# A two-layer gated block on one core: three of four token groups of the first mixture computed as sorted units with their own expert's weights

### Which function is being tuned?

```python
def _L0_ffn_ref(X, ...):               # 8 experts, D_FF = 256, the two largest
    ...
    h2 = rmsnorm(X, norm2_w).reshape(B * S, d)
    logits = h2 @ router_w
    probs = jax.nn.softmax(logits, axis=-1)
    topw, topi = jax.lax.top_k(probs, 2)
    topw = jax.nn.softmax(topw, axis=-1)
    combine = jnp.sum(jax.nn.one_hot(topi, 8) * topw[..., None], axis=1)
    shared = swiglu(h2, sh_gate, sh_up, sh_down)
    gate = jnp.einsum('td,edf->etf', h2, e_gate)
    up = jnp.einsum('td,edf->etf', h2, e_up)
    eout = jnp.einsum('etf,efd->etd', jax.nn.silu(gate) * up, e_down)
    return X + shared + jnp.einsum('etd,te->td', eout, combine)

def _L1_xattn_ref(encoder_hc, decoder_hq, w_sim, b_sim, W_qv, b_qv):   # the matching
    Sim = (hc @ w1)[:, :, None] + (hq @ w2)[:, None, :] + einsum(hc * w3, hq) + b_sim
    A = softmax(Sim, axis=2);  hq_hat = einsum('bij,bjd->bid', A, hq)
    Batt = softmax(max(Sim, axis=2), axis=1);  hc_bar = einsum('bi,bid->bd', Batt, hc)
    return concat([hc, hq_hat, hc * hq_hat, hc * hc_bar]) @ W_qv + b_qv

x = x + tanh(g_xattn[0]) * _L0_xattn_ref(layernorm(x), ctx, ctx, ...)
x = x + tanh(g_ffn[0]) * _L0_ffn_ref(layernorm(x), ...)
x = x + tanh(g_xattn[1]) * _L1_xattn_ref(layernorm(x), ctx, ...)
x = x + tanh(g_ffn[1]) * _L1_ffn_ref(layernorm(x), ...)     # 16 experts of 64, the two largest, and a shared one
```

### What does the change do?

Group 0 stays dense, but its down product is one product of full precision on unsplit weights, so ScalarE and GpSimd no longer split its hidden values. For groups 1 to 3 the (token, expert) pairs are sorted by expert: VectorE counts with one-hot marks and a counting product, GpSimd scatters each token's row twice into a table in HBM by indirect DMA, SyncE loads it back in blocks of 128 rows, and each block belongs to one expert. There are 23 blocks for groups 1 and 2, 15 for group 3, and 12 blocks of tokens in order for the shared expert: 50 units. A unit loads its expert's number into a register of TensorE, which picks the weights. Results go back to HBM, GpSimd gathers them, and VectorE adds them with the routing weights. The matching is cut into small steps at counted pauses; group 0's lies between units, that of groups 1 to 3 between the last units and the chunks of the second mixture (40 chunks as before). Its exponentials become tangents with reciprocals. Loops on the engines are written out, and GpSimd makes all split weights of the second mixture.

The diff, cut to its core:

```diff
-    TURN_AT = [(0, 4), (0, 14), (0, 15), (0, 16), (0, 17), (1, 0), (1, 1), (1, 2), (1, 3)]
-    MOE = [dict(n=NC0, s=2, per=F0 // P), dict(n=NC1, s=2, per=1)]
+SETS = ((1, 3), (3, 4))
+TOP = 2
+QUAD = 4
+QUAD_ORDER = (("tokens", 1), ("set", 0), ("tokens", 2), ("tokens", 3), ("set", 1))
+PE_ORDER = {
+    1: "turn:2",
+    3: "logits:1",
+    4: "logits:2",
+    6: "count:0",
...
+    113: "before:1",
+    115: "similar_a:1 similar_b:1",
...
+    173: "route_weights:3",
+}
...
+def blocks_of(s):
+    return (TOP * P * len(tiles_of(s)) + E0 * (P - 1)) // P
...
-            chunks(0, 0, first_steps)
-            chunks(0, 1, pick((second_steps, 0, n0), (matching(0), 0, n0)))
-            with eng.Fori(0, G - 2) as i:
-                chunks(0, i + 2, pick((matching(i), n0, 2 * n0), (matching(i + 1), 0, n0)))
...
+        # SyncE
+            def load(i):
+                s, _, first, n = QUADS[OF_EXPERTS[i]]
+                sp.wait_ge(xs_in[s], 16 * TOP * len(tiles_of(s)))
...
+                sp.dma_start(XB[:, at:at + n * D].rearrange("p (i d) -> p i d", d=D),
+                             XS[s][first * P:(first + n) * P, :].rearrange("(i p) d -> p i d", p=P)).then_inc(xb_in[i % NXB], 16)
+        # GpSimd
+            def scatter(s):
...
+                pool.indirect_dma_start(out=XS[s][:], out_offset=bass.IndirectOffsetOnAxis(ap=POS[s][:, k, i:i + 1], axis=0),
+                                        in_=HG[b // GB][:, b % GB, :], in_offset=None).then_inc(xs_in[s], 16)
+            def gather(g):
...
+                pool.indirect_dma_start(out=GY[:, gy_of(b), k, :], out_offset=None, in_=YS[s][:],
+                                        in_offset=bass.IndirectOffsetOnAxis(ap=POS[s][:, k, i:i + 1], axis=0)).then_inc(gy_in[g % 2], 16)
+        # ScalarE
+            def gate(u):
...
+                act.activation(SGU[u % 2], PS[:, UNIT_BANKS[u % 3], 0:F0], ACT.Silu).then_inc(u_sem["silu"], 1)
+            def turned_hidden(u):
...
+                act.activation(HTU[u % 2], PS[:, 2, 0:F0], ACT.Copy).then_inc(u_sem["ht"], 1)
+            def tangent(g):
+                act.wait_ge(c_sem["d"], g + 1)
+                act.activation(AMS[g], AMS[g], ACT.Tanh, scale=0.5).then_inc(c_sem["th"], 1)
+        # VectorE
+            def hidden(u):
...
+                dve.tensor_tensor(HMU[u % 3], PS[:, UNIT_BANKS[u % 3], F0:2 * F0], SGU[u % 2], ALU.mult).then_inc(u_sem["mul"], 1)
+            def soft_a(g):
+                dve.wait_ge(c_sem["th"], g + 1)
+                lnc(dve.tensor_scalar(AMS[g], AMS[g], -1.0, 1.0, ALU.mult, ALU.add))
+                lnc(dve.reciprocal(AMS[g], AMS[g]))
+        # TensorE
+            def load_expert(u):
...
+                    registers[u] = pe.value_load(EID[s][0:1, i:i + 1], min_val=0, max_val=E0 - 1)
+            def first_down(c):
+                pe.wait_ge(S["hid"], c + 1)
+                pe.matmul(PS[:, 6, :], W0D[:, c * D:(c + 1) * D], HD[c % 3][:], start=(c == 0), stop=(c == NCH0 - 1)).then_inc(S["down"], 1)
+            def gate_up(u):
...
+                x = slice(j * P, (j + 1) * P)
+                high, low = (weights_of(u, w, 2 * F0, 0, 2 * F0) for w in (W0H, W0L))
+                bank = PS[:, UNIT_BANKS[u % 3], :]
+                pe.matmul(bank, HHI[q % NXH][:, x], high, start=True, stop=False)
+                pe.matmul(bank, HHI[q % NXH][:, x], low, start=False, stop=False)
+                pe.matmul(bank, HLO[q % NXH][:, x], high, start=False, stop=True).then_inc(u_sem["gu"], 1)
+            def turn_hidden(u):
...
+                for c in range(2):
+                    ins = pe.transpose(PS[:, 2, c * P:(c + 1) * P], HMU[u % 3][:, c * P:(c + 1) * P], identf[:])
+            def down0(u):
...
+                for c in range(2):
+                    ins = pe.matmul(y, HTU[u % 2][:, c * P:(c + 1) * P], weights_of(u, W0D, 2 * D, c * D, D), start=(c == 0), stop=(c == 1))
+            def units(pause):
+                for u, (q, j) in enumerate(UNITS):
+                    gate_up(u)
+                    if u + LATE < NU:
+                        load_expert(u + LATE)
+                    pause()
...
+                    if j == 0 and q + 1 < NQ:
+                        turn_unit_tokens(q + 1)
+                    if u >= 2:
+                        turn_hidden(u - 2)
+                    if u >= 3:
+                        down0(u - 3)
+                        pause()
```

More of the change, by code:

```diff
@@ new lines, with tiles_of, set_of, quads_of_units @@
+POOL_ORDER = {
[19 rows of a table added]
+}
+BANK_ORDER = {
[5 rows of a table added]
+}
+SP_ORDER = ("load:0 load:1 load:2 load:3 load:4 load:5 store:0 store:1 load:6 store:2 load:7 load:8 load:9 store:3 store:4 store:5 store:6 "
+            "store:7 store:8 store:9")
+def tiles_of(s):
+    lo, hi = SETS[s]
+    return range(lo * GB, hi * GB)
+def blocks_of(s):
+    return (TOP * P * len(tiles_of(s)) + E0 * (P - 1)) // P
+def set_of(g):
+    return next(s for s, (lo, hi) in enumerate(SETS) if lo <= g < hi)
+def quads_of_units():
+    made = []
+    for kind, k in QUAD_ORDER:
+        if kind == "tokens":
+            made.append((None, k, 0, GB))
+        else:
+            made += [(k, None, i, min(QUAD, blocks_of(k) - i)) for i in range(0, blocks_of(k), QUAD)]
+    return made
@@ L191, in build @@
[L191 to L209, removed]
+        YB = [sb(f"YB{u}", [P, QUAD * D]) for u in range(NYB)]
@@ L224, in build @@
[L224 to L231, removed]
@@ L266, in side @@
[L266 to L272, removed]
+                                            "t32", "v", "k_sb", "max", "m", "ct", "z", "zs", "xn", "split_k", "split_q")}
+        r_sem = {n: sem(f"r_{n}") for n in ("scale", "h", "t", "ht", "lg", "lg_sb", "e", "e_t", "mb", "pos")}
+        zeros = sem("zeros")
+        xs_in = [sem(f"xs_in{s}") for s in range(len(SETS))]
@@ new lines, in build @@
+        xb_in = [sem(f"xb_in{k}") for k in range(NXB)]
+        ys_out = [sem(f"ys_out{k}") for k in range(NYB)]
+        gy_in = [sem(f"gy_in{k}") for k in range(NGY // GB)]
+        u_sem = {n: sem(f"u_{n}") for n in ("t1", "x", "gu", "silu", "mul", "t2", "ht", "dn", "y")}
+        x_sem = {n: sem(f"x_{n}") for n in ("z", "both")}
+        m_sem = {n: sem(f"m_{n}") for n in ("bc", "g", "u", "down", "yn", "silu", "hi", "yt", "scaled", "hid", "x", "lo")}
+        r1_sem = {n: sem(f"r1_{n}") for n in ("t", "lg", "ct", "h", "ht", "ct_sb", "lg_sb", "cs", "two", "low")}
@@ new lines, in high_weights, with low_weights @@
+            def high_weights(t):
+                if t == 0:
+                    pool.wait_ge(raw1_in, 16 * len(KINDS))
+                    pool.wait_ge(b_sem["zs"], B)
+                high, _, raw = second_piece(t)
+                step(pool.tensor_copy(high, raw))
+            def low_weights(t):
+                high, low, raw = second_piece(t)
+                pool.tensor_tensor(low, raw, high.bitcast(F32), ALU.subtract).then_inc(halved, 1)
+            places = [iter([(i, b, k) for i, b in enumerate(tiles_of(s)) for k in range(TOP)]) for s in range(len(SETS))]
@@ L639, in _ @@
+            pause()
+            for k in range(G * NCH1 - 1):
+                pool.wait_ge(m_sem["hi"], k + 1)
+                if k >= LAG:
+                    pool.wait_ge(m_sem["down"], NCH0 + k - LAG + 1)
+                pool.tensor_tensor(HLO[k % LAG][:], HH[k % 2][:], HHI[k % LAG][:].bitcast(F32), ALU.subtract).then_inc(m_sem["lo"], 1)
+                pause()
         @block.scalar
@@ new lines, in chunks @@
+            def chunks(pause):
+                for k in range(G * NCH1):
+                    act.wait_ge(S["g"], NCH0 + k + 1)
+                    act.wait_ge(S["hid"], NCH0 + max(k - 1, 0))
+                    act.activation(SG[k % 2][:], PS[:, k % 2, :], ACT.Silu).then_inc(S["silu"], 1)
+                    if k:
+                        leading(k - 1)
+                        pause()
+                    if k % NCH1 == LAG - 1 and k >= NCH1:
+                        out_t(k // NCH1)
+                        pause()
@@ L920, in _ @@
+            turned_weights()
+            pause()
+            dense(pause)
+            units(pause)
+            chunks(pause)
+            last = G * NCH1 - 1
+            act.wait_ge(S["hid"], NCH0 + last + 1)
+            act.wait_ge(S["down"], NCH0 + last - LAG + 1)
+            act.activation(HHI[last % LAG][:], HH[last % 2][:], ACT.Copy).then_inc(S["hi"], 1)
+            act.wait_ge(S["down"], NCH0 + last + 1)
+            act.wait_ge(S["yn"], G)
             for k in range(2):
@@ L1203, in slot, with weights_in_pieces @@
+            def weights_in_pieces(ew, first, last):
+                cf = comb[:, :, 0:ew]
+                for p in range(first, last):
+                    piece = CS[:, :, p * PIECE:p * PIECE + ew]
+                    ins = dve.tensor_copy(piece, cf)
+                    if p == 2:
+                        ins.then_inc(r1_sem["cs"], 1)
+                    else:
+                        lnc(ins)
```

(114 more changed lines are left out.)

1735 lines of the change are left out of this document (996 added, 739 removed), and 24 rows, old and new, of tables (BANK_ORDER, POOL_ORDER).

### What did one profiled run look like?

One profiled execution on the slowest core, in us unless ns is written; L12 is line 12 of the kernel. 1 busy time (PEld: TensorE's weight loads), 2 busy tenths in 40 slices (PEclk: granted clock), 3 DMA queues, 4 the chain that ended last, 5 costly groups with the idle time before them and its releaser, 6 DMA issues.

```text
span 492.5 us, 10872 instructions
## 1 busy us (share of the span) xinstructions
PE 448.5 (91%) x3671; PEld 336.4 (68%) x3671; DVE 360.6 (73%) x930; ACT 284.7 (58%) x552; POOL 319.0 (65%) x525
## 2 busy tenths in 40 slices
PE   4869888999999999999999999899989997899996
PEld 3646555766777676667767877686858775687674
DVE  3655877899988888999656747775766756877864
ACT  1224466777787874576575386536664477446452
POOL 7795889898878686557845483547635573447553
PEclk9897999999999999999999999999999999999999
DMA  7600000030101000010000000000000000000000
GB/s 210 225 1 0 2 3 2 3 120 4 49 9 56 4 0 1 1 53 2 1 2 0 1 1 2 0 0 0 0 0 1 2 1 0 21 2 21 2 21 21
DMA packets 4456, 10.42 MB, mean 21 GB/s; under 512 B 1259, under 2 KB 2411, under 8 KB 3947
## 3 DMA queue, kind: packets, MB, share of 16 engines
q1 hardware_dynamic: 4120, 9.67, 6.0%
q10 hardware_dynamic: 288, 0.14, 0.1%
HBM read 8.75 MB, written 1.05 MB: 20 GB/s over the span
## 4 chain that ended last, share of the span: by engine, by line
PE 47%; DVE 18%; POOL 15%; issue 12%; ACT 5%; DMA 1%; POOLq 0%; DVEq 0%; ACTq 0%; SPq 0%
PE PS L1706 8%; PE PS L1708 8%; PE PS L1707 8%; DVE work L1337 3%; POOL HLO L592 3%; DVE work L1342 3%; PE PS L1632 2%; PE PS L1626 2%; PE PS L1862 2%; PE PS L1621 2%; PE PS L1594 2%; PE PS L1666 2%; POOL rs L411 1%; POOL grstd L611 1%; DVE RDT L1090 1%
## 5 line engine op out<-in xcount | busy, mean ns | idle before, releaser
L592 POOL TENSOR_TENSOR HLO<-work,HHI 128x512 fp32r<-128x512 f32 x111 | 143.1, 1291 | 124.6 <-ACT HHI L827 122.9
L834 ACT ACTIVATE work<-PS 128x512 f32<-128x512 f32 x112 | 66.8, 596 | 93.3 <-PE PS L1708 90.7
L1337 DVE TENSOR_TENSOR work<-work,PS 128x512 f32<-128x512 f32 x104 | 71.0, 683 | 54.3 <-ACT work L834 31.3
L1342 DVE TENSOR_TENSOR work<-PS,work 128x512 f32<-128x512 f32 x112 | 77.2, 691 | 18.7 <-POOL HLO L592 12.2
L827 ACT ACTIVATE HHI<-work 128x512 fp32r<-128x512 f32 x111 | 69.8, 628 | 30.5 <-DVE work L1342 30.3
L1054 DVE TENSOR_REDUCE nmax<-PS 128x4 f32<-128x512 f32 x64 | 42.2, 683 | 8.2 <-PE PS L1594 7.9
L696 ACT ACTIVATE EX<-PS 128x512 f32<-128x512 f32 x64 | 35.0, 603 | 12.2 <-PE PS L1609 11.8
L1706 PE MATMUL PS<-HHI,W0H_down 128*128 128x512 f32 x72 | 34.9, 485 | 0.5 <-POOL HLO L592 0.4
L1862 PE MATMUL PS<-CWT,sel 128*128 128x512 bf16 (+1 forms) x68 | 26.5, 389 | 6.5 <-DVE work L1337 6.0
L1706 PE MATMUL PS<-H2H,W0H_gate 128*128 128x512 f32 (+1 forms) x72 | 31.4, 436 | 0.8 <-ACT work L834 0.8
L1706 PE MATMUL PS<-H2H,W0H_up 128*128 128x512 f32 (+1 forms) x72 | 29.3, 407 | 2.9 <-DVE work L1342 2.9
(11 more groups left out here) (341 smaller groups left out, 1191.9 us busy)
## 6 DMA issues: line engine op xcount, KB each, us to landing
raw<-in_first_gate_dram SPq DMA_DIRECT2D x1, 1152.0 KB, 10.4
raw<-in_first_up_dram SPq DMA_DIRECT2D x1, 1152.0 KB, 12.7
raw<-in_first_down_dram SPq DMA_DIRECT2D x1, 1152.0 KB, 5.1
X<-in_x_dram SPq DMA_DIRECT2D x4, 256.0 KB, 6.2
out_dram<-X SPq DMA_DIRECT2D x3, 256.0 KB, 2.0
raw<-in_second_gate_dram SPq DMA_DIRECT2D x1, 640.0 KB, 4.2
raw<-in_second_up_dram SPq DMA_DIRECT2D x1, 640.0 KB, 3.9
raw<-in_second_down_dram SPq DMA_DIRECT2D x1, 640.0 KB, 3.9
```

The lines of the kernel that those rows point to most:

```text
L592: pool.tensor_tensor(HLO[t][:], HH[k % 2][:], HHI[t][:].bitcast(F32), ALU.subtract).then_inc(m_sem["lo"], 1)
L834: act.activation(SG[c % 2][:], PS[:, c % 2, :], ACT.Silu).then_inc(S["silu"], 1)
L1337: dve.tensor_tensor(SG[c % 2][:], SG[c % 2][:], PS[:, 4, :], ALU.mult).then_inc(S["scaled"], 1)
L1342: dve.tensor_tensor(HH[c % 2][:], PS[:, 2 + c % 2, :], SG[c % 2][:], ALU.mult).then_inc(S["hid"], 1)
```

### What were the times without the change?

| what | value |
|---|---|
| median time | 494.56 us (494.12 to 495.58) |
| profiled execution, its own time | 494.45 us |
| its span | 492.5 us |
| TensorE busy | 448.5 us (91%), 3671 products |
| VectorE busy | 360.6 us (73%) |
| ScalarE busy | 284.7 us (58%) |
| GpSimd busy | 319.0 us (65%) |
| mean granted TensorE clock | 0.99 |
| HBM read, written | 8.75 MB, 1.05 MB |

### What was expected?

TensorE was taken as the limit: units for dense groups remove 28 us, group 0's down product adds 4, counting places about 1, the rest about even. That is 23 us off, 471 us, range 455 to 490.

### Did it help?

Change in run time: -7.1%.

The changed kernel takes 460.46 us (457.93 to 464.92) against 494.34 us (493.95 to 495.58) for the kernel before beside it: 0.9295 of the time, 95% interval 0.9274 to 0.9315. The median is 33.9 us lower. The first profiled execution took 464.92 us; it counts as slow, 1.5% above the fastest, and the ratio is taken from the three others. The kernel was run again, unchanged, as after_again: 461.33 us, ratio 0.9355 (0.9299 to 0.9411), profiled at 459.69 us with a span of 457.6 us. What follows reads that second profile unless it says otherwise. The times of the changed kernel lie further apart than those of the kernel before: 7.0 and 5.7 us between executions, against 1.6 and 2.0.

The account below looks back on a forecast made before the run.

Parts of the forecast that it names:

- That TensorE is the limit, and its work is to be counted: First mixture: TensorE busy 50.90 of 53 us of a group; three dense groups 119 us become units of 91 us.
- The size of a unit: TensorE's work per unit: three split products 0.70 us plus transposes and down products 1.13 us, 1.83 us; 50 units 91 us.
- five small pieces: In each unit, one token transpose, two hidden-value transposes and two down products, five of 128 columns, 1.13 us together.
- Group 0's down product in full precision: First mixture, group 0: four times 0.23 us against 0.70 before, over 18 chunks, adds 4 us.
- The table loads and the wait for GpSimd's halves: Possible gains per group: 2.6 us of ScalarE table loads avoided, 4.2 us of VectorE waiting; neither fully on TensorE's path.
- the handovers and the squeezed matching: Costs set about even against those gains: seven handovers per unit, and matching squeezed into the second mixture's first 30 chunks.
- The register loads that were feared: Expert units: loading an expert's number, with the scatter, might hold TensorE up 0.8 us in each of 38 units.
- the squeezed matching of groups 1 to 3: First 30 chunks of the second mixture, VectorE gaining reciprocals of 308 columns; counted about even, some us in the slower case.
- The sum: Whole kernel: 28 us removed, 4 us and about 1 us added, other effects about even: 23 us off, 471 us.
- The way to the other side: Scatter and register loads cost 38 expert units 0.8 us each, squeezed matching some us more: 503 us; slower given 0.13.

### Why was the prediction right in kind and too small?

The prediction was 471 us, 23 us off, with a range of 455 to 490; measured were 460.46 us against 494.34, 33.9 us off. The main cause of the outcome is that TensorE has less to do. It was busy for 50.2 us less in the first mixture (194.9 to 144.7 us) and for 9.8 us more in the second, into which part of the matching moved: 40.4 us less in all. Its idle time in the two mixtures did not change (21.6 and 21.5 us), and the part in front of them grew by 5.7 us. Together that is the 34.9 us between the two profiles.

- **That TensorE is the limit, and its work is to be counted: right.** The prediction took three dense groups at 119 us against 50 units at 91 us. In the units' stretch TensorE is busy for 94.8 of 98.0 us, with one matching in it. Transposes made twice in each unit lengthened the kernel by 6.8 us.
- **The size of a unit: the term that was most wrong.** The prediction gave each of its five small pieces, three transposes and two down products, 0.23 us, and came to 1.83 us a unit. A transpose of 128 columns takes one pass, not two, and costs 0.11 us: adding two to each unit lengthened it from 1.37 to 1.58 us. With its tokens' transpose an undisturbed unit costs 1.37 + 0.11 = 1.48 us, 74 us for 50, which is 17 us less than predicted. The three transposes had been priced by a row for full-precision products of the same width; those, at 0.37 us for two, were nearer. With 17 us more the prediction's own sum of TensorE's work, 28 less 4 less 1 us, becomes 40 us, and 40.4 were measured. That agreement is partly luck. With every record of TensorE counted until the next one starts, the 50 units took 80 us and not 74, since many are broken up by other steps, and the three dense groups had taken about 125 us and not 119.
- **Group 0's down product in full precision, taken as 0.2 us a chunk and 4 us in all: about right.** A chunk takes 2.26 us where it took 2.10 (both without a selector product), 3 us for 18. The product itself is shorter than was thought, 0.45 us and not 0.92, but the product behind it takes 0.64 us instead of 0.23 until the next one starts.
- **The table loads and the wait for GpSimd's halves, taken as even against the handovers and the squeezed matching: right in sum, wrong in parts.** TensorE's idle time fell from 11.4 to 7.0 us in the first mixture and rose from 10.2 to 14.5 us in the second. The register loads that were feared cost nothing: with experts fixed in the program the kernel took 462.04 against 461.33 us. Avoiding the table loads was a loss: with exponentials back in the matching, ten more loads of 1.28 us and all, it took 456.36 us, 5.0 us less. The Trainium skill, "ScalarE: Activation LUTs", section "What ACT_TABLE_LOAD costs", gives about 1283 ns for a load, and the trace agrees with 1283 ns. The reciprocal of 308 columns that replaced it takes 2.08 us of VectorE, which has no time to spare there.
- **That the squeezed matching of groups 1 to 3 costs something: right.** From 321.5 to 400 us VectorE is busy for 72.2 of 78.5 us and TensorE for 68.9. With 0.5 us a chunk taken from VectorE the kernel took 454.48 us, 6.8 us less; that edit also shortens the way from each silu to its hidden values, and the two effects were not separated.
- **Not foreseen: the 5.7 us in front.** Near 60 us a GpSimd operation that TensorE waits for starts and ends late. It starts 1.5 us later than in the kernel before (62.45 against 60.99), behind new constants for the sorting (59.48 to 61.28 us). VectorE then fills 2048 columns with zeros in 1.76 us, from 0.14 us after its start, and it takes 3.50 instead of 1.67 us. TensorE stood idle for 3.5 of 6 us there, and its granted clock was then at the lower level, 0.50, for 10.2 us, where the kernel before kept 1.00; the 2101 products in front took 145.9 us of TensorE instead of 140.8. With the fill at the program's start the operation took 1.67 us again, and the lower clock still came, in four profiles for 6.8 to 10.2 us. The gain at the end is not clear of noise alone (460.53 us); with exponentials it is 1.7 us (454.62 against 456.36 us).
- **The sum.** 494.3 less 40 us of work would give 454 us. The kernel took 460.5: the 5.7 us in front are nearly all of the difference. That work taken from TensorE does not always come through is shown by another run: one product fewer in each unit, 11.7 us of TensorE, moved the second mixture's start by 4.5 us and the median by 2.3 us, to 459.01 us.
- **The way to the other side**, that scatter and register loads hold up each expert unit by 0.8 us, did not happen: the register cost nothing, as said above, and the units' token transposes waited 2.7 us in all, attributed to issue and to no DMA. A version without the scatter was not tried.

### What carries over to other kernels?

Price a transpose by a row of a transpose and a product by a row of a product, even where both move the same number of columns: here they differ by a factor of nearly two, and 150 transposes made the largest error of the sum. When work leaves the engine that limits a stretch, ask which engine limits the stretch that receives it: an exchange that costs VectorE time (reciprocals for table loads) was a loss where VectorE was 92% busy; beside an idle VectorE it was not tried. Where steps are placed at fixed points between the units of work, taking work out of a unit may pay only until the next such step waits. And look at the stages that the change only touches: here new constants and a fill made one step 3.3 us late, TensorE's granted clock fell after that, and 5.7 us were lost in front.

### What did the runs show of the hardware that had not been expected?

- GpSimd's operation on 8 columns (1.67 us) became 3.50 us when VectorE's fill of 2048 columns ran inside it, 3.50 to 3.68 us in eight profiles, and was 1.67 us in four with the fill elsewhere. The increase, 1.83 us, is the length of the fill, 1.76 us, within 0.1. Moving the fill also moved the writes of these zeros to HBM; but they began at 64.38 us, after the 64.12 us at which the operation would have ended. The Trainium skill, "SBUF — State Buffer", section "Who interferes with whom", says that a VectorE instruction with at most one SBUF input outside its two-port modes does not contend with GpSimd on this chip. If the fill is in no such mode, the trace does not agree.
- A transpose of 128 columns of 4-byte values takes one pass of 0.11 us, where a full-precision product of 128 columns takes two passes, 0.19 us.
- TensorE's loading of a register and 76 register operations of 46 ns in front of the down products (38 units) were hidden: without them the kernel took 462.04 us, with them 461.33 us.
- An indirect DMA of 128 rows of 512 bytes occupied GpSimd for 0.96 us (scatter) or 0.94 us (gather), and one began every 1.25 us; data were there 2.2 and 2.5 us after the issue.
- After waits in the crowded stretch the granted clock fell: 0.96 in the mean from 321.5 to 400 us against 1.00 in the second mixture before, and differently in each execution (0.91 to 0.96 from 320 to 400 us in the profiles). The changed kernel's times spread by 6 to 7 us; those of the version with exponentials, in which TensorE was idle for 6.8 instead of 9.6 us from 320 to 400 us, spread by 1.2 us. That the clock makes the spread was not shown.
